# The layout change behind a convolution: pair 0 moved in parts during its convolution, writes on ScalarE's queue, reads on SyncE's

## The diff under test

Pair 0 gets the same three parts as pair 1. The six writes of a layer are issued by ScalarE: for parts 0 and 1 after the copy two steps beyond the part's last step, for the third part of pair 0 ahead of pair 1's first copy, for the third part of pair 1 ahead of the last standard deviation. The reads stay with SyncE. Channels 2 and 3 of pair 0's first two parts are read once those are written, channels 0 and 1 once all 18 steps are done, since they land on `xn[0]`. Each write has its own semaphore.

```diff
-PARTS_OUT = [((NCR, 0, H * W, ((0, 0, FA), (1, 0, FA))),),
-             ((10, 0, 10 * CE, ((0, 0, FA),)),
-              (14, 10 * CE, 14 * CE, ((1, 0, 14 * CE - WR * W),)),
-              (NCR, 14 * CE, H * W, ((1, 14 * CE - WR * W, FA),)))]
+OUT_STEPS = (10, 14, NCR)
+UP_TO = 14 * CE - WR * W
+BELOW_XN = [(0, 2, CG, 0, FA), (1, 2, CG, 0, UP_TO)]
+AFTER_XN = [(0, 0, 2, 0, FA), (1, 0, 2, 0, UP_TO)]
...
+        def write(eng, L, n, k):
+            eng.wait_ge(s_add, CRED_ADD + CONVS * L + NCR * n + OUT_STEPS[k])
+            cols = slice((0, *OUT_STEPS)[k] * CE, OUT_STEPS[k] * CE)
+            eng.dma_start(by_channel(middle[L])[n, :, cols], xc[:, n, cols]).then_inc(s_mid[n][k], 16)
...
-                for n in range(NPAIR):
-                    for done, first, last, reads in PARTS_OUT[n]:
-                        sp.wait_ge(s_add, CRED_ADD + CONVS * L + NCR * n + done)
-                        sp.dma_start(by_channel(middle[L])[n, :, first:last], xc[:, n, first:last]).then_inc(s_mid, 16)
-                        written[0] += 1
-                        sp.wait_ge(s_mid, 16 * written[0])
-                        for half, start, end in reads:
-                            at = half * WR * W
-                            sp.dma_start(in_group(half, n)[:, :, start:end],
-                                         by_group(middle[L])[n, :, :, at + start:at + end]).then_inc(s_toa, 16)
+                def read(n, half, c0, c1, start, end):
+                    at = half * WR * W
+                    sp.dma_start(in_group(half, n)[:, c0:c1, start:end],
+                                 by_group(middle[L])[n, :, c0:c1, at + start:at + end]).then_inc(s_toa, 16)
+                for k, place in enumerate(BELOW_XN):
+                    sp.wait_ge(s_mid[0][k], 16 * (L + 1))
+                    read(0, *place)
+                sp.wait_ge(s_add, CRED_ADD + CONVS * L + NCR)
+                for place in AFTER_XN:
+                    read(0, *place)
+                sp.wait_ge(s_mid[0][2], 16 * (L + 1))
+                read(0, 1, 0, CG, UP_TO, FA)
+                sp.wait_ge(s_mid[1][0], 16 * (L + 1))
+                read(1, 0, 0, CG, 0, FA)
+                sp.wait_ge(s_mid[1][1], 16 * (L + 1))
+                read(1, 1, 0, CG, 0, UP_TO)
+                sp.wait_ge(s_mid[1][2], 16 * (L + 1))
+                read(1, 1, 0, CG, UP_TO, FA)
...
+                def copied(n, at, r):
+                    copy_sums(at, r)
+                    for k in range(2):
+                        if r == OUT_STEPS[k] + 2:
+                            write(act, L, n, k)
...
                 for n in range(NPAIR):
                     at = CONVS * L + NCR * n
+                    if n:
+                        write(act, L, n - 1, 2)
...
                     for r in range(STEADY, VAR_AT[n] + 1):
-                        copy_sums(at, r)
+                        copied(n, at, r)
...
-                        copy_sums(at, r)
+                        copied(n, at, r)
+                write(act, L, NPAIR - 1, 2)
                 sd(4 * L + 3)
```

More of the change, by code:

```diff
@@ L177, in offset @@
     return float(c * FA + ki * W + kj)
-PARTS_OUT = [((NCR, 0, H * W, ((0, 0, FA), (1, 0, FA))),),
-             ((10, 0, 10 * CE, ((0, 0, FA),)),
-              (14, 10 * CE, 14 * CE, ((1, 0, 14 * CE - WR * W),)),
-              (NCR, 14 * CE, H * W, ((1, 14 * CE - WR * W, FA),)))]
-READS_A = sum(len(part[3]) for parts in PARTS_OUT for part in parts)
+OUT_STEPS = (10, 14, NCR)
+UP_TO = 14 * CE - WR * W
+BELOW_XN = [(0, 2, CG, 0, FA), (1, 2, CG, 0, UP_TO)]
+AFTER_XN = [(0, 0, 2, 0, FA), (1, 0, 2, 0, UP_TO)]
+FIRST_READS = len(BELOW_XN) + len(AFTER_XN) + 1
+READS_A = FIRST_READS + 3
 EARLY = [((0, 42), (49, 89)), ((2, 42), (51, 89))]
@@ L327, in build @@
         s_toa = sem("group_layout_loaded")
-        s_mid = sem("convolved_rows_written")
+        s_mid = [[sem(f"convolved_rows_written{n}_{k}") for k in range(3)] for n in range(NPAIR)]
         s_toc = [sem(f"channel_layout_loaded{n}") for n in range(NPAIR)]
@@ L407, in portion, with by_channel @@
             return first + n * k // len(REST), first + n * (k + 1) // len(REST)
+        def by_channel(images):
+            return images.rearrange("(n i) c h w -> n (i c) (h w)", n=NPAIR)
+        def write(eng, L, n, k):
+            eng.wait_ge(s_add, CRED_ADD + CONVS * L + NCR * n + OUT_STEPS[k])
+            cols = slice((0, *OUT_STEPS)[k] * CE, OUT_STEPS[k] * CE)
+            eng.dma_start(by_channel(middle[L])[n, :, cols], xc[:, n, cols]).then_inc(s_mid[n][k], 16)
         @block.sync
@@ L413, in by_group @@
                 return images.rearrange("(n i) (g c) h w -> n (i g) c (h w)", n=NPAIR, c=CG)
-            def by_channel(images):
-                return images.rearrange("(n i) c h w -> n (i c) (h w)", n=NPAIR)
             def in_group(half, n):
@@ L432, in load @@
                 sp.dma_start(xc[:, n, :], x.rearrange("(n i) c h w -> n (i c) (h w)", n=NPAIR)[n]).then_inc(s_x[n], 16)
-            stores, written = [0], [0]
+            stores = [0]
             load(0)
```

## The program it belongs to

```python
# convolution: kern = W x + b, summed over the 7 taps, times the sum of x over channels
kern = jnp.einsum('bchw,fc->bfhw', x, kernel_w) + kernel_b[None, :, None, None]
kern = kern.reshape(B, O, K, H, W)
out = jnp.einsum('bchw,bokhw->bohw', x, kern)
# group stage: 16 groups of 4 channels, 9 shifted windows each
motif = patches.reshape(B, G, Cg * 9, L).reshape(B, G, 9, Cg, L)
...                                   # nearest neighbour of each window by squared distance
term = jnp.floor(motif * motif_nn * c_max[..., None, None] / Cg)
out_ser = motif * batch_mask + term   # then added back at the windows' places
```

## Baseline

| | |
|---|---|
| time, median of 3 | 1377.04 us (1376.99 to 1377.32) |
| profiled execution's own time | 1379.26 us |
| its span | 1377.5 us |
| VectorE busy | 1163.9 us (84%) |
| ScalarE busy | 815.6 us (59%) |
| TensorE matmuls busy | 791.0 us (57%) |
| GpSimd busy | 477.6 us (35%) |
| VectorE idle before L957, the normalising, ended by the read of `convolved`, both layers | 54.0 us |
| chain that ended last, share of line "DMA convolved<-shared" | 7% |

### One profiled run, no edit

The page is one execution under the profiler, slowest core; times in us unless marked ns, Lnnn a source line. Parts: engine busy times, 40 slices in busy tenths (PEclk is TensorE's granted clock), DMA queues, the critical chain, the costliest instruction groups (busy, mean ns, idle before and its releaser), DMA issues.

```text
span 1377.5 us, 11560 instructions
## 1 busy us (share of the span) xinstructions
PE 791.0 (57%) x3126; PEld 408.7 (30%) x3126; DVE 1163.9 (84%) x1419; ACT 815.6 (59%) x645; POOL 477.6 (35%) x501
## 2 busy tenths in 40 slices
PE   0666049999136555555507750699980555565554
PEld 0222024444013333333303320344440233333332
DVE  5788189988879998999758881999796999989995
ACT  0442056337368897999603511644472898979993
POOL 2545033040054543454205541320400554435540
PEclk9998569999668999999958985899995799989997
DMA  7029700003143337333930396000033233363354
GB/s 288 0 109 240 195 10 0 0 0 140 79 142 90 103 90 204 102 92 106 322 124 1 146 234 175 0 0 0 1 140 160 81 100 97 107 188 97 96 140 113
DMA packets 21771, 148.40 MB, mean 108 GB/s; under 512 B 5616, under 2 KB 6512, under 8 KB 17648
## 3 DMA queue, kind: packets, MB, share of 16 engines
q1 hardware_dynamic: 11664, 96.02, 22.4%
q0 software_dynamic: 10080, 52.08, 13.2%
HBM read 90.68 MB, written 57.02 MB: 107 GB/s over the span
## 4 chain that ended last, share of the span: by engine, by line
DVE 33%; PE 23%; DMA 20%; issue 14%; ACT 6%; DVEq 2%; POOL 1%; SPq 0%; ACTq 0%; POOLq 0%
PE banks L1216 11%; DVE work L385 10%; DMA work<-factors,where 10%; DMA convolved<-shared 7%; PE banks L1180 5%; PE banks L1252 4%; DVE work L1005 3%; DVE work L1100 3%; PE banks L1229 3%; DVE act_a L1112 3%; DVE shared L992 2%; DVE shared L957 2%; DVE work L1104 2%; ACT shared L759 2%; ACT work L757 2%
## 5 line engine op out<-in xcount | busy, mean ns | idle before, releaser
L385 DVE SCALAR_TENSOR_TENSOR work<-work,weight,shared 128x2016 f32<-128x2016 f32 (+2 forms) x252 | 398.2, 1606 | 41.3 <-POOL work L627 32.7
L614 POOL DMA_INDIRECT work<-factors,where x126 | 252.7, 2005 | 398.7 <-DVE work L385 240.4
L783 ACT ACTIVATE work<-work 128x2016 int16<-128x2016 f32 x168 | 314.9, 1876 | 101.4 <-DVE work L385 101.4
L1252 PE MATMUL banks<-work,by_half 128*128 128x336 f16 x1008 | 191.3, 331 | 293.5 <-DVE work L1100 171.3
L1005 DVE CUSTOM_DVE_ANT_1 work<-shared 128x4418 uint8<-128x4418 f32 (+2 forms) x56 | 265.9, 4804 | 0.1
L787 ACT ACTIVATE work<-work 128x2016 f16<-128x2016 int8 x112 | 210.9, 1883 | 3.6
L1252 PEld LDWEIGHTS banks<-work,by_half 128*128 128x128 f16 x1008 | 92.5, 104 | 386.6 <-DVE work L1100 204.4
L1252 PE MATMUL banks<-work,by 128*128 128x336 f16 x1008 | 185.3, 324 | 0.0
L1216 PE MATMUL banks<-shared,ident 128*128 128x470 f32 x240 | 112.3, 550 | 94.5 <-DVE shared L957 83.9
L1252 PEld LDWEIGHTS banks<-work,by 128*128 128x128 f16 x1008 | 104.4, 104 | 54.4
L567 POOL TENSOR_TENSOR shared<-shared,work 128x512 f32 (+1 forms) x72 | 91.9, 1280 | 75.9 <-DVE work L897 75.9
(11 more groups left out here) (160 smaller groups left out, 978.2 us busy)
## 6 DMA issues: line engine op xcount, KB each, us to landing
factors<-shared SPq DMA_DIRECT2D x8, 2352.0 KB, 7.0
act_a<-convolved SPq DMA_DIRECT2D x6, 2352.0 KB, 14.5
shared<-in_x_dram SPq DMA_DIRECT2D x2, 4608.0 KB, 19.0
convolved<-shared SPq DMA_DIRECT2D x2, 4608.0 KB, 12.9
first_layer<-act_a SPq DMA_DIRECT2D x6, 1008.0 KB, 11.4
out_dram<-act_a SPq DMA_DIRECT2D x6, 1008.0 KB, 11.4
convolved<-shared SPq DMA_DIRECT2D x2, 2560.0 KB, 24.7
convolved<-shared SPq DMA_DIRECT2D x4, 1024.0 KB, 13.3
```

Of the source, the lines that this page charges most:

```text
L385: eng.scalar_tensor_tensor(out=pt[:, m % NBUF, k0:k1 + 1, :], in0=wins, scalar=weight[:, j:j + 1], in1=f, op0=ALU.mult, op1=ALU.mult).then ...
L614: pool.indirect_dma_start(nb[:, n % NSLOT, at:at + size], None, kept[L].rearrange("p (e o) -> (p e) o", o=1), IndirectOffsetOnAxis(where[: ...
L783: act.activation(first.bitcast(I16), pt[:, m % NBUF].rearrange("p k e -> p (k e)"), ACT.Copy, bias=-0.5, scale=2.0).then_inc(s_q, 1)
L1252: ins = pe.matmul(banks[:, 2 * c + h, 0:HB], lhs[:, :], part.bitcast(F16)[:, at:at + HB], start=(K * ki + k == 0 and lhs is by_half), stop ...
```

## On the chip

Change in run time: -3.1%.

| | before | after |
|---|---|---|
| time, median | 1377.01 us (1376.67 to 1377.32) | 1334.62 us (1333.08 to 1335.33) |
| ratio | | 0.9691, 95% interval 0.9674 to 0.9707 |
| span of the profiled execution | 1377.5 us | 1333.5 us |
| VectorE idle before the normalising, ended by the read of `convolved`, both layers | 54.0 us | 10.2 us |
| chain that ended last, share of "DMA convolved<-shared" | 7% | 2% |

The change made the kernel 42.4 us faster. VectorE and ScalarE do the same work as before (1163.8 and 815.6 us busy); what went is idle time between convolution and group stage.

A forecast was written before the change was run, and what follows sets the result against it. The prediction took the chain of layout-change DMAs before normalising to bound, then the statistics: normalising 19.5 us earlier, less 1 us of stall, net 18.5 us a layer, 37 in all, giving 1340 us, range 1329 to 1353.

The forecast's parts named there:

- The wait between statistics and normalising, 27.5 us a layer, is what can be won.: Behind the convolution, both layers: statistics stand at 147.7 us, normalising starts at 175.5; beyond about 27.5 us the statistics bind.
- Pair 0 is done by about 112 us.: Pair 0's write and half its reads fall into its own convolution, where engines are idle; done by about 112 us.
- Pair 1's first part leaves at about 117 us and lands by 125.5.: Pair 1's first write leaves ScalarE at about 117 us and, alone, lands by 125.5 instead of 140.0.
- ScalarE's wait for pair 0's last addition costs 1 us.: ScalarE waits for that addition before copying pair 1's first sums; 1 us of PE stall charged.
- From there 23 us of reads at 202 GB/s, 5 to 6 us of writes and 2 us to land.: Behind pair 1's first part: 4.7 MB of reads, 2 MB of writes at the lone write's rate, then landing.
- the 156 of the sum: Predicted start of normalising, about 156 us, 19.5 us earlier than before, ahead of the 1 us stall charge.
- the 37 forecast: Predicted gain over both layers: net 18.5 us a layer, 37 us in all.
- What follows only shifts.: After normalising starts, the rest is bound by VectorE and should only shift.
- The rival: reads and writes on two queues slow each other and the first write takes its 25 us again, 1387 us.: Also both convolutions stretched by some 5 us; nothing gained, about 1387 us; chance of slower 0.03.

## Looking back

### Why the prediction was right, and which term was mis-sized

The forecast was 1340 us in a range of 1329 to 1353; it came to 1334.62.

The main cause of the gain: pair 0's reads no longer stand ahead of pair 1's first write. Before, those reads went out at 107.5 us, moved about 205 GB/s and were at work for 23 us, and pair 1's first part, issued at 114.8 us behind them, started its first packet only at 131.4 us and took 25.2 us to land. Now pair 0's traffic is nearly over by 112 us, and the write takes 7.8 us. With this alone, all transfers on one queue and in turns as before, the kernel took 1341.6 us: 35.0 of the 42.4 us. The queue for the writes alone, with pair 0 moved late, gave 1355.5 us, 21.1 us of gain. On top of the early move it adds the remaining 7 us: 5.3 us against a kernel with all transfers on one queue in the changed kernel's order (1339.9 us), and 1.6 us of order of issue, which is within what the runs scatter.

Point by point:

- *The wait between statistics and normalising, 27.5 us a layer, is what can be won.* It held. VectorE's idle time there went from 54.0 to 10.2 us over both layers, and the span from 1377.5 to 1333.5 us.
- *Pair 0 is done by about 112 us.* It held: the engines are 99% busy from 108 to 112 us, 12% from 112 to 115, and idle until 117.7.
- *Pair 1's first part leaves at about 117 us and lands by 125.5.* It held: issued at 117.7, landed at 125.5.
- *ScalarE's wait for pair 0's last addition costs 1 us.* Charged too high. The statistics came 0.8 us later, 148.5 for 147.7 us, but 0.5 us of that was there when pair 1 began, and the other 0.3 us is no sure cost of the wait: a kernel with the same wait, in which two reads of pair 1 went out at once on two queues, had its statistics at 147.6 us. On the path the charge was not paid: the first part landed at 125.5 us, as the sum had it before the charge.
- *From there 23 us of reads at 202 GB/s, 5 to 6 us of writes and 2 us to land.* This term was mis-sized: 30.5 us in all, and measured were 28.0 us. It charged reads and writes one after the other, each at its rate alone, but on two queues they mix: from 139 to 145 us, with the last write among the reads, the engines moved 331 GB/s, and with all on one queue 204 GB/s in the same stretch. No row ahead of the forecast had a price for landing either: normalising began 0.7 us after the last packet's end, where the sum had 2 us. (The reads are 4704 KB, which is 4.8 and not 4.7 MB, so they were even charged a little low.) So normalising started at 153.6 us, not at the 156 of the sum or the 157 with the 1 us of stall. Over two layers these 3.4 us are the 7 us between the gain of 44.0 us in the profiled executions and the 37 forecast; 5 of them are this term, 2 the stall. In the medians the gain was 42.4 us.
- *What follows only shifts.* It held: from the second normalising to the end it took 520.5 us before and 520.7 after.
- *The rival: reads and writes on two queues slow each other and the first write takes its 25 us again, 1387 us.* It did not happen here: the first write took 7.8 us, and the convolutions were not stretched by 5 us, as the statistics came only 0.8 us later. Part of it is real: with pair 0 moved late the first write took 20.6 us even on its own queue. Its first packet started only 6.2 us after the issue, and then it shared the engines with the reads.

Why two queues mix well but two reads do not: a read of this layout fills 32 partitions that all lie in one half, and moves about 205 GB/s with the engines 98% busy. The load of `x` into 128 partitions moved 388 GB/s. The packet records of the kernel before leave little to packet size or direction: packets of 18.8 KB took 1.47 us into the 32 partitions, and 0.70 us out of 128 partitions (`factors`, written from `shared`). Packets of 8.1 KB took 0.62 us (median) when `out_dram` was stored from 32 partitions, and packets of 8.2 KB 0.31 us when `convolved` was written from 128. The Trainium skill, "SBUF — State Buffer", section "Door 1: The DMA port swizzle", says that partitions 0 to 63 reach 8 of 16 DMA ports and 64 to 127 the other 8, with an asymptote of about 218 GB/s for 8. The rows here agree with it in size, though no run moved the read to other partitions. While one engine carries a write packet it leaves the ports to the others' reads, which would explain 331 GB/s; that is argued, not shown apart.

With both halves' reads on two queues at once, the rate was 236 GB/s. The Trainium skill, "SBUF — State Buffer", section "Can I just issue two DMAs to hit both halves?", says no and gives a gain of 6% measured; here it was about 15% over 205 GB/s, still far from double. The Trainium skill, "DMA: Bandwidth & Descriptors", section "Issuing engines are not separate DMA queues", says that issuing on several engines saves only the time of issue. Here the measurement differs, though SyncE issued the last write no later than ScalarE did (129.6 against 130.2 us): with writes on their own queue pair 1's move took 35.8 us from its first issue, on one queue 40.9 us.

Left open: the last 5 us a layer. The last write, issued at 130.2 us, takes 15.8 us behind reads already in flight. Holding the reads back cut it to 6.4 us, in a kernel that also moved one read to the other queue, and the later reads ate the gain (1337.6 us). A single read that fills both halves' partitions was not tried.

### What to carry to other kernels

Follow a chain of transfers back to the first one that is late, and ask what stands ahead of it; here it was bulk traffic for the same later stage that could have run while the engines were idle. Let a write that others wait for meet empty engines; another issuing engine does not give it that, for with reads under way the write's first packet started 6.2 to 6.5 us after the issue instead of 0.8 us. Where reads and writes must overlap, two queues can carry more than one; here a read into few partitions went with a write at 331 GB/s, and another such read brought only 236.

### What the runs showed that was not expected

- A write on ScalarE's queue started its first packet 0.8 us after issue with the engines empty, and 6.2 to 6.5 us after issue while SyncE's queue had reads of 18.8 KB packets (1.47 us each) under way.
- Read packets grow cheaper beside writes: from 139 to 145 us packets of 10.6 KB took 0.83 us with all transfers on one queue and 0.45 us among write packets in the changed kernel (medians of the packet records).
- Two reads on two queues were served in turns: 16 packets of the one, then 16 of the other, though the one's packets had 10.6 KB and the other's 18.8 KB.
